# Gated two-layer block, expert layer: per-batch scatter of token numbers, tiles that gather, add and scatter

## What was changed

Xscr and Yscr are gone. Each batch's X and its two normalisation factors are stored to XR as soon as they are known. The slot of a token is its expert's stretch of 1024 places plus its rank in it, so that it depends on no later batch; only the token's number is scattered to it, into IDT, which is filled with a number out of range at the start of the kernel. Once the counts are final, the start of each of the 15 tiles in IDT is worked out, the tile's 128 numbers are loaded, its rows are gathered from XR by them, normalised by ScalarE, transposed, split and multiplied. The bias is one more matmul in each tile's accumulation. VectorE scales the result and adds the gathered row, and GpSimd scatters the tile straight to the output. The rank matmuls are done in three parts (batches 0 to 5, 6, 7), the end of the last attention steps is reordered on TensorE, and eight of the expert weights' low parts are made by VectorE where it was four.

```diff
-TILES = B + NE - 1
+PARTS = 1
+WIDTH = P // PARTS
+TILES = 15
+GRAINS = TILES * PARTS
+CAP = B * P
+ROW = D + 2
+ROWS = 5
+NOBODY = 4096
+IDS = (NE - 1) * CAP + GRAINS * WIDTH
...
-        Xscr = nc.dram_tensor("Xscr", [TILES * P, D], F32).ap()
-        Yscr = nc.dram_tensor("Yscr", [TILES * P, D], F32).ap()
+        XR = nc.dram_tensor("XR", [B * P, ROW], F32).ap()
+        IDT = nc.dram_tensor("IDT", [IDS, 1], U32).ap()
+        out_rows = out.rearrange("b p d -> (b p) d")
...
+            sp.wait_ge(consts_made, 7)
+            sp.dma_start(IDT.rearrange("(p a) n -> p (a n)", p=P), pad_ids).then_inc(idt_made, 16)
...
+            def store_rows(b):
+                sp.wait_ge(y1_acc, b + 1)
+                sp.dma_start(XR[b * P:(b + 1) * P, 0:D], X[:, b, :]).then_inc(xr_stored, 16)
+                sp.wait_ge(ln_bias, b + 1)
+                sp.dma_start(XR[b * P:(b + 1) * P, D:ROW], rb[:, b, :]).then_inc(xr_stored, 16)
+            XR_AT = {15: 0, 17: 1, 19: 2, 21: 3, 23: 4, 24: 5, 26: 6, 29: 7}
+            for n in range(N_EARLY, NE * KT):
+                load_expert(chunk_of(n))
+                if n in XR_AT:
+                    store_rows(XR_AT[n])
...
+            sp.wait_ge(bases_made, 1)
             for j in range(TILES):
-                sp.dma_start(Xscr[j * P:(j + 1) * P], zeros).then_inc(xscr_zero, 16)
-            for c in range(C_REST, C_ALL):
-                load_expert(c)
-                if c == chunk_of(6 * KT):
-                    sp.wait_ge(o1_mm, 2 * QUADS1)
-                    sp.dma_start(ebias, expert_b).then_inc(eb_loaded, 16)
-            def load_tile(j):
-                sp.dma_start(xs_raw[:, j % 4, :], Xscr[j * P:(j + 1) * P]).then_inc(xs_loaded[j % 4], 16)
-            sp.wait_ge(scattered, 16 * B)
-            for j in range(4):
-                load_tile(j)
-            for j in range(TILES):
-                if j + 4 < TILES:
-                    sp.wait_ge(xs_T, j + 1)
-                    load_tile(j + 4)
-                sp.wait_ge(y_copied, j + 1)
-                sp.dma_start(Yscr[j * P:(j + 1) * P], ys[:, j % 4, :]).then_inc(y_stored[j % 4], 16)
-            for b in range(B):
-                sp.wait_ge(e_acc, b + 1)
-                sp.dma_start(out[b], X[:, b, :]).then_inc(out_stored, 16)
-            sp.wait_ge(out_stored, 16 * B)
+                at = [sp.value_load(tile_info[0:1, PARTS * j + q:PARTS * j + q + 1], min_val=0, max_val=IDS - WIDTH)
+                      for q in range(PARTS)]
+                if j == 0:
+                    sp.wait_ge(scattered, 16 * B)
+                for q in range(PARTS):
+                    sp.dma_start(idxs[q * WIDTH:(q + 1) * WIDTH, j:j + 1], IDT[bass.ds(at[q], WIDTH)]).then_inc(idx_loaded[j], 16)
...
-            pool.wait_ge(slots_made, 1)
-            pool.wait_ge(xscr_zero, 16 * TILES)
-            for b in range(B):
-                pool.wait_ge(xn_rows, b + 1)
-                pool.indirect_dma_start(Xscr, bass.IndirectOffsetOnAxis(slot[:, b:b + 1], 0), work[:, b, :], None
-                                        ).then_inc(scattered, 16)
-            for k in range(4):
-                pool.wait_ge(y_stored[k], 16 * len(range(k, TILES, 4)))
-            pool.wait_ge(scattered, 16 * B)
-            for b in range(B):
-                pool.indirect_dma_start(work[:, b, :], None, Yscr, bass.IndirectOffsetOnAxis(slot[:, b:b + 1], 0)
-                                        ).then_inc(yrow_loaded[b], 16)
+            for b in range(HALF, B):
+                keep_id(b)
+            def gather(j):
+                if j == 0:
+                    pool.wait_ge(xr_stored, 32 * B)
+                    pool.wait_ge(p1_T, 4 * QUADS1)
+                    pool.wait_ge(o1_back, QUADS1)
+                pool.wait_ge(idx_loaded[j], 16 * PARTS)
+                if j >= ROWS:
+                    pool.wait_ge(y_done, j - ROWS + 1)
+                    pool.wait_ge(xn_made, j - ROWS + 1)
+                pool.indirect_dma_start(row_of(j), None, XR, bass.IndirectOffsetOnAxis(idxs[:, j:j + 1], 0),
+                                        bounds_check=B * P - 1, oob_is_err=False).then_inc(gathered[j % ROWS], 16)
+            def keep_rows(j):
+                pool.wait_ge(y_done, j + 1)
+                pool.indirect_dma_start(out_rows, bass.IndirectOffsetOnAxis(idxs[:, j:j + 1], 0), ys[:, j % 4, :], None,
+                                        bounds_check=B * P - 1, oob_is_err=False).then_inc(out_stored[j % 4], 16)
+            for j in range(ROWS):
+                gather(j)
+            for j in range(TILES):
+                keep_rows(j)
+                if j + ROWS < TILES:
+                    gather(j + ROWS)
...
+            def tile_norm(j):
+                act.wait_ge(gathered[j % ROWS], 16 * (j // ROWS + 1))
+                if j >= 2:
+                    act.wait_ge(xs_T, j - 1)
+                act.activation(xn_of(j), row_of(j)[:, 0:D], ACT.Identity, bias=row_of(j)[:, D + 1:D + 2],
+                               scale=row_of(j)[:, D:D + 1]).then_inc(xn_made, 1)
             def tile_high(j):
                 act.wait_ge(xs_T, j + 1)
@@ -1096,15 +1151,13 @@
                     act.wait_ge(e_mm, j - 1)
                 act.copy(XST[:, j % 2, 0], bank[4 + j % 2].rearrange("p (k t) -> p k t", k=KT)).then_inc(xs_hi, 1)
-            act.wait_ge(b1_mm, B)
-            tile_high(0)
+            act.wait_ge(y1_mm, B)
+            tile_norm(0)
+            tile_norm(1)
             for j in range(TILES):
-                if j + 1 < TILES:
-                    tile_high(j + 1)
-                act.wait_ge(e_mm, j + 1)
-                if j >= 4:
-                    act.wait_ge(y_stored[j % 4], 16 * (j // 4))
-                act.copy(ys[:, j % 4, :], bank[j % 4]).then_inc(y_copied, 1)
+                tile_high(j)
+                if j + 2 < TILES:
+                    tile_norm(j + 2)
...
-            def slot_rows(b):
-                if b == 0:
-                    dve.wait_ge(p1_T, 4 * QUADS1)
-                    dve.wait_ge(o1_back, QUADS1)
-                dve.tensor_scalar(work[:, b, :], X[:, b, :], meanvar[:, b, 0:1], rstd[:, b:b + 1],
-                                  ALU.subtract, ALU.mult).then_inc(xn_rows, 1)
-            link(dve.memset(chosen[:, 0, :], 0.0))
+            def slots(first, last, rank):
+                n = last - first
+                sq = scratch[:, 0:n * NE].rearrange("p (b e) -> p b e", b=n)
+                link(dve.tensor_tensor(sq, rank.rearrange("p (b e) -> p b e", b=n), oneh[:, first:last, :], ALU.mult))
+                link(dve.tensor_reduce(slotf[:, 0:n], sq, AX_X, ALU.add))
+                dve.tensor_copy(slot[:, first:last], slotf[:, 0:n]).then_inc(slots_made, 1)
...
-            for b in range(B - 1):
-                slot_rows(b)
-            choose(B - 1, 0)
...
+            dve.wait_ge(g1_rank, 3)
+            slots(B - 1, B, bank[1][:, 0:NE])
+            dve.wait_ge(tables_made, 10)
+            sq = scratch[:, 0:NE * NF].rearrange("p (e f) -> p e f", e=NE)
+            link(dve.tensor_tensor(sq, bank[1][:, NE:2 * NE].unsqueeze(2).broadcast_to([P, NE, NF]), starts, ALU.is_gt))
             link(dve.tensor_reduce(tiles_of, sq, AX_X, ALU.add))
+            sq = scratch[:, 0:NE * NE].rearrange("p (e f) -> p e f", e=NE)
             link(dve.tensor_tensor(sq, tiles_of.unsqueeze(1).broadcast_to([P, NE, NE]), earlier, ALU.mult))
             link(dve.tensor_reduce(first_of, sq, AX_X, ALU.add))
-            link(dve.scalar_tensor_tensor(out=sq, in0=first_of.unsqueeze(1).broadcast_to([P, B, NE]), scalar=float(P),
-                                          in1=bank[2][:, 0:B * NE].rearrange("p (b e) -> p b e", b=B),
-                                          op0=ALU.mult, op1=ALU.add))
-            link(dve.tensor_tensor(sq, sq, oneh[:, :, :], ALU.mult))
-            link(dve.tensor_reduce(slotf, sq, AX_X, ALU.add))
-            dve.tensor_copy(slot[:, :], slotf).then_inc(slots_made, 1)
-            slot_rows(B - 1)
-            tl = routing[:, 0:TILES * NE].rearrange("p (j e) -> p j e", j=TILES)
-            link(dve.tensor_tensor(tl, first_of.unsqueeze(1).broadcast_to([P, TILES, NE]),
-                                   iota_tiles.unsqueeze(2).broadcast_to([P, TILES, NE]), ALU.is_le))
+            tl = scratch[:, 0:GRAINS * NE].rearrange("p (j e) -> p j e", j=GRAINS)
+            firsts = first_of.unsqueeze(1).broadcast_to([P, GRAINS, NE])
+            link(dve.tensor_tensor(tl, firsts, iota_tiles.unsqueeze(2).broadcast_to([P, GRAINS, NE]), ALU.is_le))
             link(dve.tensor_reduce(blockf, tl, AX_X, ALU.add))
-            link(dve.tensor_scalar(blockf, blockf, -1.0, float(NE + 1), ALU.mult, ALU.add))
-            dve.tensor_copy(tile_block[0:1, 0:TILES], blockf[0:1, :]).then_inc(blocks_made, 1)
-            for b in range(B):
-                if b < KT:
-                    c = C_POOL + b
-                    _, hi, lo = expert_chunk(c)
```

(159 more changed lines are left out.)

117 lines of the change are left out of this document (69 added, 48 removed).

## The computation

```python
def _L1_ffn_ref(x, gate_w, gate_b, expert_w, expert_b):
    xf = x.reshape(-1, x.shape[-1])
    gate_logits = xf @ gate_w.T + gate_b
    selected = jnp.argmax(jax.nn.softmax(gate_logits, axis=-1), axis=-1)
    out = jnp.zeros((xf.shape[0], expert_w.shape[1]), dtype=xf.dtype)
    for j in range(expert_w.shape[0]):
        yj = xf @ expert_w[j].T + expert_b[j]
        out = out + jnp.where((selected == j)[:, None], yj, 0.0)
    return out.reshape(*orig_shape[:-1], expert_w.shape[1])
...
x = x + tanh(g_xattn[1]) * _L1_xattn_ref(_layernorm(x), ...)
x = x + tanh(g_ffn[1]) * _L1_ffn_ref(_layernorm(x), ...)
```

## The kernel as it stood

| what | us |
|---|---|
| median of three runs | 1118.12 |
| the profiled execution | 1118.72 |
| its span in the trace | 1117.0 |
| TensorE matmul busy | 1034.9 |
| VectorE busy | 608.1 |
| ScalarE busy | 512.5 |
| GpSimd busy | 405.7 |

### Its profile

The page is one execution under the profiler, slowest core; times in us unless marked ns, Lnnn a source line. Parts: engine busy times, 40 slices in busy tenths (PEclk is TensorE's granted clock), DMA queues, the critical chain, the costliest instruction groups (busy, mean ns, idle before and its releaser), DMA issues.

```text
span 1117.0 us, 15659 instructions
## 1 busy us (share of the span) xinstructions
PE 1034.9 (93%) x5820; PEld 855.8 (77%) x5820; DVE 608.1 (54%) x1051; ACT 512.5 (46%) x1188; POOL 405.7 (36%) x316
## 2 busy tenths in 40 slices
PE   7999899999999999999999999999999688885792
PEld 5888788888888888888888888677788466663581
DVE  6612355555555555555555558647565788857322
ACT  5322345555555555555555446440234677763130
POOL 2400433333333333333333325426034766644103
PEclk9999999999999999999999999999999899985796
DMA  9837522222222222222222223210014311103445
GB/s 307 233 108 207 156 85 85 85 86 88 90 88 93 83 96 87 85 86 85 85 85 86 85 86 120 69 57 20 1 48 155 101 30 39 30 11 94 160 151 179
DMA packets 86042, 109.63 MB, mean 98 GB/s; under 512 B 8264, under 2 KB 42824, under 8 KB 85968
## 3 DMA queue, kind: packets, MB, share of 16 engines
q1 hardware_dynamic: 84688, 104.43, 29.6%
q0 software_dynamic: 1280, 4.20, 1.1%
HBM read 79.76 MB, written 28.84 MB: 97 GB/s over the span
## 4 chain that ended last, share of the span: by engine, by line
PE 80%; DVE 8%; ACT 3%; issue 3%; DMA 3%; POOL 2%; SPq 0%; POOLq 0%; DVEq 0%; ACTq 0%
PE PS L423 24%; PE PS L425 24%; PE PS L424 23%; PE PS L1628 5%; PE PS L1523 1%; DVE work L1396 1%; PE PS L1802 1%; ACT work L1040 1%; PE PS L1815 1%; DVE work L1384 1%; DVE max L1403 1%; POOL work L787 1%; POOL Xscr L824 1%; DMA Kscr<-arena 1%; PE PS L1920 1%
## 5 line engine op out<-in xcount | busy, mean ns | idle before, releaser
L423 PE MATMUL PS<-arena 128*128 128x512 f32 (+2 forms) x1076 | 401.1, 373 | 15.7 <-DVE arena L1123 7.1
L425 PE MATMUL PS<-arena 128*128 128x512 f32 (+2 forms) x1076 | 394.9, 367 | 0.0
L424 PE MATMUL PS<-arena 128*128 128x512 f32 (+2 forms) x1060 | 389.1, 367 | 0.0
L423 PEld LDWEIGHTS PS<-arena 128*128 128x128 f32 x1076 | 205.0, 191 | 56.2 <-issue 11.5
L723 POOL TENSOR_TENSOR work<-work,rinv 128x1024 f32<-128x1024 f32 x64 | 121.3, 1895 | 338.8 <-DVE rinv L1225 338.8
L425 PEld LDWEIGHTS PS<-arena 128*128 128x128 f32 x1076 | 204.8, 190 | 33.7
L424 PEld LDWEIGHTS PS<-arena 128*128 128x128 f32 x1060 | 202.5, 191 | 30.3
L914 ACT ACTIVATE work<-PS,nmax 128x256 f32<-128x256 f32 x256 | 119.2, 471 | 68.2 <-DVE nmax L1209 68.2
L1209 DVE TENSOR_REDUCE nmax<-PS 128x2 f32<-128x512 f32 x128 | 87.6, 686 | 77.5 <-PE PS L425 77.5
L907 ACT CAST arena_end<-PS 128x512 fp32r<-128x512 f32 x64 | 37.5, 586 | 178.4 <-PE PS L425 178.4
L423 PE MATMUL PS<-arena,arena_end 128*128 128x512 f32 x264 | 109.6, 415 | 2.2 <-DVE arena_end L1218 1.5
(11 more groups left out here) (156 smaller groups left out, 1245.2 us busy)
## 6 DMA issues: line engine op xcount, KB each, us to landing
arena<-Kscr SPq DMA_DIRECT2D x64, 256.0 KB, 3.0
arena<-Vscr SPq DMA_DIRECT2D x64, 256.0 KB, 2.6
raw<-in_Wq SPq DMA_DIRECT2D x32, 256.0 KB, 3.5
Kscr<-arena SPq DMA_DIRECT2D x32, 256.0 KB, 2.8
Vscr<-arena SPq DMA_DIRECT2D x32, 256.0 KB, 2.9
raw<-in_Wo SPq DMA_DIRECT2D x32, 256.0 KB, 3.5
raw<-in_expertT SPq DMA_DIRECT2D x32, 256.0 KB, 2.6
Xscr<-arena_end SPq DMA_DIRECT2D x15, 256.0 KB, 3.5
```

The costliest lines, as they stand in the source:

```text
L423: pe.matmul(acc, w[0], m[0], start=first, stop=False)
L424: pe.matmul(acc, w[0], m[1], start=False, stop=False)
L425: return pe.matmul(acc, w[1], m[0], start=False, stop=last)
```

## Timing with the edit

Faster: a run takes 0.66% less time than it did.

The kernel after the change took 1110.47 us (median of six runs, 1108.31 to 1112.71) against 1117.47 us before in the same series; the ratio is 0.9934, with a 95% interval of 0.9915 to 0.9954. Where only a gain of 2% or more is called faster, this is "the same", to which the forecast gave a chance of 0.02. The time lies well above the forecast range of 1086 to 1103. The profiled execution took 1111.00 us, its span in the trace is 1109.2.

The account below looks back on a forecast made before the run. The prediction took a serial chain at the end (gating, scatter, tiles, gather, store), with no engine full, to set the time; 11 + 1.5 + 16.3 - 3.7 = 25 us off 1118.1 gave 1093 us, between 1086 and 1103.

Parts of the forecast that it names:

- the end of the kernel: After the last expert matmul: 21.8 us shrink to one addition, one scatter and waits, about 5.5 us; 16.3 us saved.
- the stretch before them: Before the first expert matmul: about 11 us saved by a shorter chain, perhaps another 1.5 by the reordered attention end.
- a sum of about 16: Last gate product to first expert matmul: choice to split, with some handover, takes about 16 us instead of 27.2.
- A tile's extra matmul: Tile loop: one more wide matmul costs about 0.25 us on a 3.19 us tile, 3.7 us for fifteen.
- The reordering on TensorE: End of the attention: the last output product starts before a gate product, saving perhaps 1.5 us.
- The strongest way to the other side: Tile loop: GpSimd's gathers and scatters at 2.6 us instead of 1.27 make tiles 5.2 us; kernel ends near 1117 us.

## Review

### Why the prediction was wrong

The direction was right, and so was the reason for it: the end of the kernel shrank from 21.8 to 6.0 us, because the eight gathers, the additions and the stores that waited for all tiles became one addition and one scatter behind each tile. That saving of 15.8 us (forecast 16.3), read from the two traces, is the main cause of the 7 us that the change brought: the tiles took back 8.9 us of it, and the stretch before them, which was to save 12.5, saved 0.9. Two costs that the forecast left out or had too small explain most of the miss.

**The step that failed: the token numbers were counted as landed in time.** The forecast replaced 27.2 us between the last gate product and the first expert matmul by a sum of about 16: choice and rank, tables, load of the numbers, one gather, normalisation, transposes, split. The scatter of the numbers had no term in it, and no reason was given for that. The stretch measured 25.4 us (1020.2 to 1045.6). The last scatter landed 11.8 us after its issue, the eight of them after 13.5 us in the median, and the first list was loaded 12.0 us after the last issue. With the numbers laid 64 bytes apart, in a table 16 times as large, the scatters landed in 4.2 us and the kernel took 1102.8 us, by its ratio to the kernel before 7 us less than the changed kernel. The list was then loaded 3.5 us after the last issue, when the tables (where each tile starts in the list) were done; the last scatter had landed before them, and a sum without a term for it would have been right. So 8.5 us of the 17.4 that the forecast missed by are the drain of 4-byte writes that lie side by side. Without any scatter of numbers, the weight chunks and row stores that share the DMA engines landed in 4 to 5 us instead of 8 to 10, so it was the scatters that held up the others. The reverse falls too: with the last batch's normalisation factors made before the scatters, seven of the eight landed after the last weight chunk had landed and the last packet had begun, at the same pace of one every 2.2 us as in the changed kernel. Writing 64 bytes for each number was as quick as 4 bytes at the same distance (list loaded 3.5 us after the last issue), so the size of a write is not the cause.

The Trainium skill, in "DMA: Bandwidth & Descriptors", section "Queues, rings and completion order", says that a transfer's semaphore increment lands only after every earlier write of that DMA engine. The trace agrees in this: two weight chunks and an 8-byte-wide store, issued between 1015.6 and 1016.4 us, landed only after 15.4 to 15.6 us. Why neighbouring 4-byte writes are slow is left open: whether they meet in one line of the memory or in a larger piece, and how small a distance would do, was not tried.

**A tile's extra matmul was mis-sized.** The forecast put one more wide matmul at 0.25 us, 3.7 us in 15 tiles. It cost 0.60 a tile, 8.9 us in all. Without the matmul a tile took 3.19 us again and the kernel 1100.1; with the same matmul filled up to 128 rows a tile took 3.41 and the kernel 1105.3. So 0.22 us are the matmul and 0.38 the change from 128 rows to 40 and back, in which TensorE did not load the next weights ahead. That is 5.2 us of the miss. The Trainium skill, in "TensorEngine Tiling (Array Packing)", section "Key Properties", says: "Changing tiling mode (not just tile) drains the TensorE". The trace agrees as far as it goes, since the load of the next weights began 0.43 us after the start of the 40-row matmul instead of 0.08; it does not name the mode that either matmul ran in.

**The end of the attention.** The reordering on TensorE was to save 1.5 us; that it did is not shown. The last batch's statistics came 2.8 us earlier (1009.8 against 1012.6), but 2.2 us of that lie in the twelve matmuls of the last output product: they followed each other every 0.43 us before, at a granted clock of 0.50, and every 0.23 us after, at 1.00. The forecast had no term for the clock. From 990 to 1000 us it was the other way round, with a mean of 0.83 before and 0.66 after, and what set it was not tested. The batch's gate product ended 0.9 us later than before (1020.2 against 1019.3). GpSimd could have made the batch's factors at 1010.9 and made them at 1014.0, because it was issuing four scatters of numbers first. Putting the factors first alone left the time at 1110.4 us: the first scatter then came 3.7 us later and the last 1.6 us earlier, but the list was loaded 0.7 us later, since the drain set it.

**What held.** The strongest way to the other side, GpSimd's gathers and scatters with a range test at 2.6 us each, did not come: each held GpSimd for 1.0 us, and the tiles without the bias matmul kept the old 3.19 us. Its price was summed too low: 15 tiles of 5.2 us instead of 3.19 are 30 us more, not 27. The end was right within 0.5 us.

The miss adds up: 8.5 us drain, 5.2 the bias matmul, 0.5 at the end, and 3.1 left in the first piece, of which 2.4 are the gate product that ended at 1020.2 instead of 1017.8 (1019.3 less 1.5). That is 17.3 of 17.4 us. The pieces are those of one execution of each kernel; executions of kernels that hardly differ up to there made the last addition of the attention anywhere from 1007.5 to 1012.4 us, so that the sum closes to 0.1 us is luck.

### What to carry to other kernels

A scatter of tiny items is not free because it is small: give it a term for its landing, and lay the items 64 bytes apart if other transfers, or the next step, wait behind it. A matmul over 40 rows was not cheaper here than one over 128, and between full-height matmuls it was dearer (0.60 us a tile against 0.22): try filling the rows up with zeros. Before comparing two profiled executions piece by piece, look at the granted clock of each piece and at how far apart they are before the edit acts. When work moves out of a serial end into a loop, price it at the pitch of the loop and look whether the loop's engine can still load ahead across it.

### What the runs showed of the hardware that had not been expected

- Eight scatters of 128 numbers of 4 bytes into dense lists needed 23.7 to 26.7 us from the first issue until the list could be loaded, and stalled single 2048-byte packets of other transfers for up to 7.7 us (84 ns is usual). At a distance of 64 bytes the same scatters landed in 4.2 us. Side by side, 128 numbers landed every 2.2 us.
- The DMA share in the profile read 1.08 at 50 GB/s: a high share with few GB/s means packets that stand still.
- With the last batch's factors made before the scatters, the last packet of a scatter began at 1025.5 us (DMA share 0.00 from 1028 to 1038), and seven of the eight scatters landed after it, the last at 1038.0: by this trace, writes were outstanding 12.5 us after the last packet on record.
- The same addition in the first attention began between 147.9 and 152.3 us in kernels that hardly differ before it, so single profiled spans carry some 4 us of start that has nothing to do with the edit. In the latest of them the granted clock was 0.86 from 28 to 40 us, against 1.00 in the changed kernel.
- Between 990 and 1000 us the granted clock was 0.66, 0.83 or 1.00 in kernels with nearly the same work there.
